# The rotary products of a decoder layer dealt anew between VectorE, GpSimd and PSUM

## What was changed

The copy of q and k with the bias by ScalarE stays. VectorE, after its shuffle, now forms the sine product straight from the PSUM bank, with the bias added, and so frees the bank. GpSimd does the cosine product and then the sum; before it did both products and VectorE the sum. ScalarE's rounding of the sum moves from units 7 and 11 to 9 and 12, VectorE's low part from 8 and 12 to 12 and 14, and the third weighted product (`weighted`, kt = 2) on TensorE from unit 13 to 14. VectorE waits for the tables ahead of its first operation on x. Semaphore counts follow.

```diff
@@ PE
-                    if u in (5, 9, 13):
+                    if u in (5, 9, 14):
                         weighted(s, g, (u - 5) // 4)
@@ ACT projected
-                act.activation(rope[:, g % 2, c, 0, :], bankA_of(use)[:], ACT.Identity, bias=bqkv[:, g % G, c:c + 1]).then_inc(a_copied, 1)
+                act.activation(rope[:, g % 2, c, 0, :], bankA_of(use)[:], ACT.Identity, bias=bqkv[:, g % G, c:c + 1]).then_inc(rope_in, 1)
@@ ACT run_step
-                        if u in (7, 11):
-                            stack_hi(s + 2, g, u // 11)
+                        if u in (9, 12):
+                            stack_hi(s + 2, g, u // 12)
@@ POOL
-            def turned(s, g, c):
-
+            def turned(s, g, c, use):
+
+                a, b = rope[:, g % 2, c, 0, :], rope[:, g % 2, c, 1, :]
                 pool.wait_ge(rope_swap, 2 * s + c + 1)
-                for part, table in ((1, cos_t), (0, sin_t)):
-                    a = rope[:, g % 2, c, part, :]
-                    pool.tensor_tensor(a, a, table, ALU.mult).then_inc(rope_mul, 1)
+                pool.tensor_tensor(b, b, cos_t, ALU.mult).then_inc(rope_cos, 1)
+                pool.wait_ge(a_read, read_by_dve(use))
+                pool.wait_ge(rope_cos, 2 * s + c + 1)
+                pool.tensor_tensor(a, a, b, ALU.add).then_inc(rope_sum, 1)
@@ DVE
-            def swapped(n_act, g, c):
-
-                hold(dve, dve_passed, a_copied, n_act + 1)
-                dve.stream_shuffle(rope[:, g % 2, c, 1, :], rope[:, g % 2, c, 0, :], SWAP).then_inc(rope_swap, 1)
-
-            def rotated(s, g, c):
-
-                dve.wait_ge(rope_mul, 4 * s + 2 * c + 2)
+            def turned_sin(s, g, c, use):
+
+                hold(dve, dve_passed, rope_in, 2 * s + c + 1)
                 a = rope[:, g % 2, c, 0, :]
-                dve.tensor_tensor(a, a, rope[:, g % 2, c, 1, :], ALU.add).then_inc(rope_sum, 1)
+                dve.stream_shuffle(rope[:, g % 2, c, 1, :], a, SWAP).then_inc(rope_swap, 1)
+                dve.wait_ge(rope_swap, 2 * s + c + 1)
+                dve.scalar_tensor_tensor(a, bankA_of(use)[:], bqkv[:, g % G, c:c + 1], sin_t, ALU.add, ALU.mult).then_inc(a_read, 1)
@@ DVE run_step
                     if more >= 2 and u in (3, 5):
-                        n_act = 6 if g == 0 else ACT_LOOP + ACT_BATCH * b + 3 * (g - 1)
-                        swapped(n_act + u // 5, g, u // 5)
+                        turned_sin(s + 2, g + 2, u // 5, step_qkv(b, g, u // 5))
...
-                        if u in (5, 9):
-                            rotated(s + 2, g, u // 9)
-                        if u in (8, 12):
-                            rotated_lo(s + 2, g, u // 12)
+                        if u in (12, 14):
+                            rotated_lo(s + 2, g, u // 14)
@@ DVE start
             dve.wait_ge(const_loaded, 16)
+            dve.wait_ge(tables_loaded, 16)
             for tt in range(TT):
                 x_lo(0, tt, (None, tt))
             for n, (g, c) in enumerate(((0, 0), (0, 1), (0, 2), (1, 2), (1, 0), (1, 1))):
                 w_part_lo(n, g, c)
             for c in range(2):
-                swapped(c, 0, c)
+                turned_sin(0, 0, c, (None, TT + c))
...
             for c in range(2):
-                rotated(0, 0, c)
-            for c in range(2):
                 rotated_lo(0, 0, c)
             for c in range(2):
-                swapped(4 + c, 1, c)
+                turned_sin(1, 1, c, (None, TT + 4 + c))
             sort_counts()
...
-            for c in range(2):
-                rotated(1, 1, c)
```

More of the change, by code:

```diff
@@ L221, in decoder_layer @@
         a_done, a_read, a_copied, xT_hi_ready = sem("a_done"), sem("a_read"), sem("a_copied"), sem("xT_hi_ready")
-        rope_swap, rope_mul, rope_sum = sem("rope_swap"), sem("rope_mul"), sem("rope_sum")
+        rope_in, rope_swap = sem("rope_in"), sem("rope_swap")
+        rope_cos, rope_sum = sem("rope_cos"), sem("rope_sum")
         rope_hi, rope_lo = sem("rope_hi"), sem("rope_lo")
@@ L270, in copied_by_act, with read_by_dve @@
         def copied_by_act(uses):
-            return sum(uses.count(c) for c in "qkv")
+            return uses.count("v")
+        def read_by_dve(use):
+            b, i = use
+            if b is None:
+                return i + 1 - copied_by_act(A_FIRST[:i + 1])
+            return DVE_LOOP + DVE_BATCH * b + i + 1 - copied_by_act(A_STEPS[:i + 1])
         A_LOOP, A_BATCH = len(A_FIRST), len(A_STEPS)
@@ L472, in bank_free @@
                     both = False
-                if both or older[-1] in "qkv":
+                if both or older[-1] == "v":
                     pe.wait_ge(a_copied, acts)
-                if both or older[-1] not in "qkv":
+                if both or older[-1] != "v":
                     pe.wait_ge(a_read, dves)
@@ L595, in run_step @@
                         if g == 2 and u == 0:
-                            pe.wait_ge(a_read, DVE_LOOP + DVE_BATCH * b + TT)
+                            pe.wait_ge(a_read, DVE_LOOP + DVE_BATCH * b + 2 + TT)
                         if c < 2:
@@ L710, in d_part @@
                 times(d_bank[:], hT_hi, hT_lo, lambda k: (down_hi[:, k, :], down_lo[:, k, :])).then_inc(d_done, 1)
-            pe.wait_ge(a_read, DVE_LOOP + DVE_BATCH * (NB - 1) + (E + 1) * KT + TT)
+            pe.wait_ge(a_read, DVE_LOOP + DVE_BATCH * (NB - 1) + 2 + (E + 1) * KT + TT)
             pe.wait_ge(prep_lo, KT)
@@ L976, in run_step @@
                 if more >= 2:
-                    turned(s + 2, g, 0)
-                    turned(s + 2, g, 1)
+                    turned(s + 2, g, 0, step_qkv(b, g, 0))
+                    turned(s + 2, g, 1, step_qkv(b, g, 1))
                 diagonal(s, 1)
@@ L997, in _ @@
                 for c in range(2):
-                    turned(s, s, c)
+                    turned(s, s, c, (None, TT + 4 * s + c))
             run_step(0, 0)
@@ L1108, in out_reads @@
                 last = isinstance(b, int) and b == NB - 1
-                return DVE_LOOP + DVE_BATCH * b + ((E + 1) * KT if last else DVE_BATCH - TT)
+                return DVE_LOOP + DVE_BATCH * b + (2 + (E + 1) * KT if last else DVE_BATCH - TT)
             def moments(b):
```

## The computation

```python
qkv = x @ w_qkv + b_qkv
q, k, v = jnp.split(qkv.reshape(B, S, H, 3 * hd).transpose(0, 2, 1, 3), 3, axis=-1)
cos, sin = (sin_cach, cos_cach)              # the two tables stand exchanged
q = q * cos + rotate_half(q) * sin
k = k * cos + rotate_half(k) * sin
logits = jnp.einsum('bhqd,bhkd->bhqk', q, k) / math.sqrt(hd)
score = jax.nn.softmax(jnp.where(causal, logits, jnp.float32(-9000000000000000.0)), axis=-1)
attn = jnp.einsum('bhqk,bhkd->bhqd', score, v).transpose(0, 2, 1, 3).reshape(B, S, D)
x = _layernorm(x + attn @ w_o + b_o)
...
```

## The kernel as it stood

| | |
|---|---|
| time, median of 3 runs (lowest to highest) | 817.21 us (815.71 to 819.88) |
| the profiled execution: its own time, its span | 817.9 us, 816.2 us |
| TensorE busy in the span | 724.2 us (89%) |
| VectorE busy | 527.7 us (65%) |
| ScalarE busy | 301.9 us (37%) |
| GpSimd busy | 226.9 us (28%) |
| TensorE busy from 140 to 215 us | 70.09 of 75 us |
| VectorE busy from 140 to 215 us | 55.87 of 75 us |

### Profiler output for the unedited kernel

One profiled execution on the slowest core, in us unless ns is written; L12 is line 12 of the kernel. 1 busy time (PEld: TensorE's weight loads), 2 busy tenths in 40 slices (PEclk: granted clock), 3 DMA queues, 4 the chain that ended last, 5 costly groups with the idle time before them and its releaser, 6 DMA issues.

```text
span 816.2 us, 14413 instructions
## 1 busy us (share of the span) xinstructions
PE 724.2 (89%) x4404; PEld 556.7 (68%) x4405; DVE 527.7 (65%) x1349; ACT 301.9 (37%) x599; POOL 226.9 (28%) x280
## 2 busy tenths in 40 slices
PE   4768989899988999889987756999999999999994
PEld 3635756677665767557754544888888888888883
DVE  3776877677767777676787552465656656656663
ACT  3324554424644346444466512222222222222220
POOL 0503433436235342543332240011111211111111
PEclk9859999999999999999999986899999999999998
DMA  8567443304532143412446310010010110111010
GB/s 242 154 177 210 130 131 78 78 2 130 157 100 53 24 130 87 142 43 63 120 131 216 103 61 17 14 37 25 26 39 26 39 39 26 39 31 33 30 34 3
DMA packets 41333, 65.70 MB, mean 80 GB/s; under 512 B 11207, under 2 KB 13255, under 8 KB 41296
## 3 DMA queue, kind: packets, MB, share of 16 engines
q1 hardware_dynamic: 36768, 56.85, 26.0%
q0 software_dynamic: 2800, 8.43, 2.8%
q10 hardware_dynamic: 1728, 0.01, 0.1%
HBM read 26.43 MB, written 14.46 MB: 50 GB/s over the span
## 4 chain that ended last, share of the span: by engine, by line
PE 77%; DVE 10%; issue 5%; ACT 2%; POOL 2%; DMA 2%; DVEq 0%; POOLq 0%; SPq 0%; ACTq 0%
PE A L451 11%; PE A L452 11%; PE A L453 11%; PE num L556 5%; PE B L521 5%; PE B L670 4%; PE den L556 4%; PE C L543 4%; DVE B L1067 2%; PE num L451 2%; PE num L453 2%; PE num L452 2%; PE C L453 2%; PE C L451 2%; PE C L452 2%
## 5 line engine op out<-in xcount | busy, mean ns | idle before, releaser
L451 PE MATMUL A<-arena 128*128 128x512 f32 (+2 forms) x472 | 178.9, 379 | 6.2 <-DVE arena L1293 2.9
L452 PE MATMUL A<-arena 128*128 128x512 f32 (+2 forms) x472 | 173.9, 368 | 0.0
L453 PE MATMUL A<-arena 128*128 128x512 f32 (+2 forms) x472 | 173.2, 367 | 0.0
L1067 DVE CUSTOM_DVE_ANT_0 B<-B,cst 128x128 f32<-128x128 f32 (+3 forms) x256 | 122.1, 509 | 52.6 <-PE B L521 50.4
L451 PEld LDWEIGHTS A<-arena 128*128 128x128 f32 x472 | 91.2, 193 | 25.8 <-issue 7.9
L1293 DVE TENSOR_TENSOR arena<-B,arena 128x512 fp32r<-128x512 f32 x77 | 53.0, 688 | 80.1 <-ACT arena L874 80.1
L788 ACT ACTIVATE probsA<-C 128x512 f32<-128x512 f32 (+1 forms) x128 | 62.2, 492 | 109.9 <-PE C L543 109.8
L521 PE MATMUL B<-arena 96*128 96x256 f32 (+2 forms) x256 | 80.3, 360 | 24.0 <-DVE mx L1067 21.8
L453 PEld LDWEIGHTS A<-arena 128*128 128x128 f32 x472 | 91.0, 193 | 14.8
L452 PEld LDWEIGHTS A<-arena 128*128 128x128 f32 x472 | 91.3, 193 | 11.9
L925 POOL TENSOR_TENSOR rope<-rope,cst 128x512 f32<-128x512 f32 x64 | 88.4, 1412 | 25.0 <-DVE rope L1046 25.0
(11 more groups left out here) (153 smaller groups left out, 1291.6 us busy)
## 6 DMA issues: line engine op xcount, KB each, us to landing
arena<-rope SPq DMA_DIRECT2D x192, 128.0 KB, 2.4
probsB<-sorted_rows SPq DMA_DIRECT2D x20, 256.5 KB, 2.7
sorted_rows<-ybuf SPq DMA_DIRECT2D x20, 256.0 KB, 4.0
x_in<-in_x_dram SPq DMA_DIRECT2D x4, 1024.0 KB, 6.6
rows<-in_x_dram SPq DMA_DIRECT2D x4, 1024.0 KB, 6.9
x_in<-in_ctx_dram SPq DMA_DIRECT2D x2, 1024.0 KB, 8.1
rope<-in_ctx_dram SPq DMA_DIRECT2D x2, 1024.0 KB, 7.6
probsA<-in_L_attn_w_qkv_dram SPq DMA_DIRECT2D x2, 768.0 KB, 8.2
```

Source lines behind the costliest of these rows:

```text
L451: pe.matmul(o, l_hi, r_hi, start=first, stop=False)
L452: pe.matmul(o, l_hi, r_lo, start=False, stop=False)
L453: return pe.matmul(o, l_lo, r_hi, start=False, stop=last)
L1067: a = dve.tensor_tensor_reduce(scores, scores, mask[:, S - w:S], 1.0, -3.0e38, ALU.add, ALU.max, mx[:, qt, h:h + 1])
```

## Forecast, written ahead of the run

In the attention steps TensorE was taken as nearly full, losing most to waits for VectorE. 817.2 us, less 7 (maxima), less 4 (weighted product), plus 4.2 (late start) gave 810.4, taken as 811; range 803 to 819.

## Measured

The edit cost 0.68% of the run time.

The changed kernel takes 823.11 us (median of 7 runs, 821.52 to 826.62) against 817.31 us (median of 7, 815.71 to 819.88): ratio 1.0068, 95% interval 1.0044 to 1.0093. It is slower, and its time lies outside the predicted range. The profiled execution took 821.58 us, its span is 819.8 us against 816.2 us.

What follows compares the result with a forecast made beforehand.

Steps and rivals of the forecast that it cites:

- this term: Start: VectorE waits for the tables until about 15.5 us instead of beginning at 10.65; 4.8 us lost, less 0.6 us saved.
- the 0.6 us: Start: time expected to be saved on VectorE before the first row maxima, set against the 4.8 us lost.
- the gain in the attention steps: Attention steps: about half of TensorE's 14 us behind VectorE's maxima back, 7 us; 4 us more from the later weighted product.
- the 11 us: Attention steps: the expected 7 us from VectorE's relief and 4 us from moving the third weighted product, taken together.
- two sine products (1.4 us): Units 3 to 5 of a step: VectorE gains two operations reading PSUM, about 1.4 us, and loses 2.7 us.
- GpSimd keeps four operations in a step: Attention steps: GpSimd's count of operations for each step stays at four; no gain or loss was put on it.
- The durations assumed on VectorE: Rotation on VectorE: the sum took 1.75 us beside a working GpSimd; a PSUM sum of the sine product's size took 0.69 us.
- its 0.42 us: Third weighted product, moved behind unit 14: hides its 0.42 us wait for the diagonal, 14 times, at most 6 us, say 4.
- The way to the other side: Attention steps: stacking transfers about 1 us late, sine products hold maxima, no gain, start late: 821 us; slower chance 0.14.

## Looking back

### Why the prediction was wrong

The prediction said 811 us; the changed kernel took 823.1 us against 817.3 us, ratio 1.0068 (1.0044 to 1.0093).

**The main cause is the wait for the sine and cosine tables, put ahead of VectorE's first operation on x: 4.4 of the 5.8 us.** With this wait moved back to just ahead of the first sine product, and all the rest of the change left in, the kernel took 818.7 us, a ratio of 1.0002 (0.9985 to 1.0019) to the kernel before. With this wait alone added to the kernel before it took 821.9 us, 4.6 us more. The prediction had this term, 4.8 us lost less 0.6 us saved, and its sum was right: VectorE's first operation on x went from 10.65 to 15.38 us and the first row maximum from 46.53 to 50.57 us, 4.0 us late. Its two parts were each too small. The wait alone made the first maximum 5.1 us late (51.65 us), and the rest of the change alone made it 1.3 us early (45.22 us); the 0.6 us had been taken without a measured row.

**The step that failed is the gain in the attention steps.** The prediction took 14 us for what TensorE loses there to VectorE's maxima and expected half of it back once the sum left VectorE, and 4 us more from the third weighted product one unit later. The traces show 13.9 us of such waits before and 13.8 us after, and the steps from the first normalization to the last took 375.9 us instead of 376.6. Of the 11 us, 0.7 came, and it did not come by way of the waits: the kernel before had two steps of group 2 (each batch has four steps, groups 1 to 4) with a dip of the granted clock, of 24.6 us instead of 23.1, and the changed kernel had none. Step for step at full clock the changed kernel is some 2.5 us longer (375.9 us against 376.6 less twice 1.6). Group 3 gained 0.5 us a step; groups 1, 2 and 4 lost. Two steps of the reasoning failed here, one on VectorE and one on GpSimd.

**On VectorE, fewer microseconds of work between the maxima were taken for a gain in every step.** The prediction set two sine products (1.4 us) against the sum and its wait (2.7 us). That relief came only where the sum had made TensorE wait: in groups 2 and 3 the waits for the maxima fell from 1.57 to 0.99 us a step. In group 4, where there had been none, the sine product now stands ahead of a maximum that TensorE needs, and TensorE waits 0.72 us there. With the products and the sum alone dealt anew, and every unit as before, a step of group 4 took 32.76 us against 32.15 and one of group 1 took 25.97 against 25.26. All its attention steps took 378.4 us without a dip, against 376.6 us with two dips, or about 373.5 without (an estimate), in the kernel before. With the sine product cut to one column the wait in group 4 fell to 0.31 us and the step by 0.4 us (31.92 against 32.35).

**On GpSimd, the path behind VectorE was left out.** The prediction noted that GpSimd keeps four operations in a step and went on as if that meant that GpSimd would not matter. It did matter. In a step of group 3 before the change, GpSimd's diagonal (the causal mask on a diagonal block of the exponentials) ended at 252.85 us and the second weighted product, which needs it, began at 252.91. TensorE had been held up by VectorE just long enough not to see GpSimd. The path from the first diagonal through four operations of about 1.3 us to the second took 6.6 us before and after. In the changed kernel TensorE waits 0.53 us for it in that step, and 4.1 us more for such diagonals over all steps. Two runs show that this caps the steps of group 3. With the sine product cut to one column TensorE waited 5.2 us less for the maxima, but such a step kept its 23.31 us. With GpSimd's cosine product cut to one column the waits for the maxima stayed at 14.6 us, and the step went to 22.70 us; one of group 2 went from 23.45 to 22.73. The 0.5 us that group 3 gained in the changed kernel came from elsewhere: the kernel before with only the units moved has 0.4 us of it (23.39 against 23.81), and the one with only the products and the sum dealt anew less than 0.1 us (23.75).

**The durations assumed on VectorE were nearly right.** The first sum of a step had taken 1.75 us beside a busy GpSimd, and the sine product took 0.75 us in all 32 uses, where 0.69 had been assumed. The Trainium skill, "SBUF — State Buffer", section "Who interferes with whom", says that a VectorE instruction with two SBUF inputs contends with a GpSimd instruction that reads SBUF, and that one with at most one SBUF input (outside the two-port modes) does not. By that rule the sum would meet GpSimd and the product, whose other tensor comes from PSUM, would not; the trace agrees, with 1.75 us and 0.75 us. But the two sine products stand between shuffle and maximum in units 3 and 5: a score product waited 0.71 us for the maximum behind the first of them and 0.27 us for a later one. A good part of what the sum cost was spent again there.

**The third weighted product gave less than its 0.42 us.** Its wait for the diagonal fell only to 0.23 us, 1.4 us over all steps. The fourth, now closer behind, waited longer: in group 4 it went from 0.43 to 0.70 us. ScalarE's waits of 2.6 us ahead of the transposes did vanish.

**The way to the other side** that the prediction named (late stacking transfers, sine products in front of the maxima, no gain in the steps while the start stays late, 821 us) is what happened, for the most part; the prediction gave a slower kernel a chance of 0.14. The late transfers held a score product four times, 1.8 us in all; the kernel before with only the units moved has such waits too, 1.4 us.

What is left open: the time of every one of these kernels depends on the granted clock too, whose median over a kernel's runs lies between 0.955 and 0.964 (before 0.960 on one chip and 0.955 on another, changed 0.964). In the profiled execution of the changed kernel the clock was low in the first three of the 16 groups of products of the last output projection (products of 0.63 us where full clock gives 0.39), and that projection took 1.6 us longer than before; the feed-forward parts behind it, which the change does not touch, were 0.9 us shorter. With only the unit moves the kernel took 821.5 us (ratio 1.0044, 1.0020 to 1.0068), although its attention steps, 378.1 us with four dips of the clock, come to about 372 at full clock (an estimate), less than those of the kernel before (373.5). The dips come behind waits of TensorE, but the kernel before has the same waits in a step with a dip and in one without. No run tells what decides it. Why the first batch of the changed kernel loses most (26.58 us in its group 1, against 25.34 in the third batch) was not followed up either.

### What to carry to other kernels

A wait added at the head of an engine's program costs about what the transfer lands late (4.7 us late, 4.4 to 4.6 us slower here), if the whole start hangs on that engine: put it just ahead of the first instruction that reads the data. Before crediting relief of one engine to the bottleneck, look at the next operand that the bottleneck needs: where its producer ends within a tenth of a microsecond of being needed, that producer caps the gain, however idle it is over the whole span (GpSimd was at 28%). Relief behind the start of that path is worth the path's slack, here 0.06 us, and not the waits that are recorded for the first engine; with the products and the sum alone dealt anew a step of group 3 gained just that, 23.75 us against 23.81. And work moved off one place of an engine's program arrives at another: ask in each kind of step what now stands behind it.

### What the runs showed of the hardware

- A VectorE sum of two SBUF tensors, 128x512 float32, took 0.68 us alone and 1.75 us beside GpSimd's product, while a product of a PSUM bank, a bias per partition and an SBUF table took 0.75 us in all of its 32 uses, GpSimd busy or not.
- The granted clock dips within some attention steps for a few microseconds, down to its lower level of 1.2 GHz (0.50 between 334 and 336 us in the kernel before), and such a step is about 1.6 us longer. The dips come behind waits of TensorE (busy 0.74 of the 2 us from 330 to 332 us, the clock still full), and not behind all of them. Which steps they meet changes with the kernel: group 2 of the second and third batch in the kernel before, none in the changed one. So two profiles can differ by some microseconds without any difference in what the engines wait for; steps are to be compared at the same granted clock.
